# Graph attention with a layer norm: one maximum per block of queries, an eleven-slot ring, all low parts on VectorE

## What was changed

The maximum is taken once over the eight groups of a block, so it is folded, turned, reduced and spread once a block instead of twice, and the two half sums of a block become one that accumulates over eight groups in PSUM. The ring has 11 slots in place of 8. The low part goes into the same memory as the slot that it is computed from (`p_lo` and `ring` share their addresses), and its buffers are 11 instead of 2. All low parts are VectorE's; GpSimd refills a slot after the product with its low part is done. The exponentials follow the scores by 9 steps (4 before) and the products by 10 (6 before). The mask comes in pieces of one group, not of two, and the steps of the work at a block's end have moved.

```diff
 GB = KT // GK
-CG = GB // 2
+RING = 11
 NG = NB * GB
 VW = D + 2
 EW = D + 2
 ES = 2
 EO = D + 4
 OW = D + 1
-LAG_EXP = 4
-LAG_PV = 6
+LAG_EXP = 9
+LAG_PV = 10
 STEPS = NG + LAG_PV
...
-    ring = sb("ring", [P, GB, GW], FP32)
+    with ExitStack() as early:
+        ring = sb("ring", [P, RING, GW], FP32, early)
+    p_lo = sb("p_lo", [P, RING, GW], F32R)
     p_hi = sb("p_hi", [P, 2, GW], F32R)
-    p_lo = sb("p_lo", [P, 2, GW], F32R)
     top = sb("top", [P, GW], FP32)
-    part = sb("part", [P, QT, OW], FP32)
...
-            def mask_piece(b, m):
-                if b >= NB:
-                    return
-                sp.wait_ge(masked, GB * b + 2 * m - 2)
-                sp.dma_start(mask_in[:, m % 2], mask[b, m]).then_inc(mask_loaded[m % 2], 16)
+            def mask_group(g):
+                if g < NG:
+                    b, j = divmod(g, GB)
+                    sp.wait_ge(masked, g - 1)
+                    sp.dma_start(mask_in[:, g % 2], mask[b, j // 2][:, GW * (j % 2):GW * (j % 2 + 1)]).then_inc(mask_loaded[g % 2], 16)
...
             def spread_max(c):
                 pe.wait_ge(max_found, c + 1)
                 if c > 0:
-                    pe.wait_ge(shifted, CG * c)
+                    pe.wait_ge(shifted, GB * c)
                 for t in range(QT):
-                    own = tops[:, c // 2 % 2, t, c % 2:c % 2 + 1].broadcast_to([P, P])
+                    own = tops[:, c % 2, t, 0:1].broadcast_to([P, P])
                     last = nc.tensor.transpose(spread[:, P * t:P * (t + 1)], own, ident[:])
                 last.then_inc(max_spread, 1)
             def weigh(p, half):
-                c, i = divmod(p, CG)
+                c, i = divmod(p, GB)
                 if half == 0:
-                    pe.wait_ge(lo_ready[p % 2], p // 2 + 1)
+                    pe.wait_ge(lo_ready, p + 1)
...
-                        last = nc.tensor.matmul(o[:, 0:VW], p_lo[:, p % 2, at], v_hi[:, tile], start=False, stop=final)
+                        last = nc.tensor.matmul(o[:, 0:VW], p_lo[:, p % RING, at], v_hi[:, tile], start=False, stop=final)
...
-                chunk = t // CG - 1 if t % CG == 0 and 0 < t <= NG else None
+                chunk = t // GB - 1 if t % GB == 0 and 0 < t <= NG else None
...
             def low_parts(g):
                 dve.wait_ge(hi_ready, g + 1)
-                if g > 1:
-                    dve.wait_ge(pv_done, g - 1)
-                nc.vector.tensor_tensor(p_lo[:, 1], ring[:, g % GB], p_hi[:, 1], ALU.subtract).then_inc(lo_ready[1], 1)
+                nc.vector.tensor_tensor(p_lo[:, g % RING], ring[:, g % RING], p_hi[:, g % 2], ALU.subtract).then_inc(lo_ready, 1)
...
             def base(e):
-                dve.wait_ge(g_part_made, QT * (e + 1))
+                dve.wait_ge(self_made, QT * (e + 1))
                 for t in range(QT):
-                    nc.vector.scalar_tensor_tensor(total[:, t], e_in[:, t, ES:ES + OW], part_w[:, t, 2:3], total[:, t],
+                    nc.vector.scalar_tensor_tensor(e_in[:, t, ES:ES + OW], g_val[:], part_w[:, t, 2:3], e_in[:, t, ES:ES + OW],
                                                    ALU.mult, ALU.add).then_inc(base_made, 1)
             def add_part(c):
                 dve.wait_ge(part_taken, QT * (c + 1))
-                if c % 2 == 0:
-                    dve.wait_ge(base_made, QT * (c // 2 + 1))
-                else:
-                    dve.wait_ge(part_added, c)
-                nc.vector.tensor_tensor(total[:], total[:], part[:], ALU.add).then_inc(part_added, 1)
+                dve.wait_ge(base_made, QT * (c + 1))
+                nc.vector.tensor_tensor(total[:], total[:], e_in[:, :, ES:ES + OW], ALU.add).then_inc(part_added, 1)
...
-            for t in range(STEPS + 6):
-                i = t % CG
+            for t in range(STEPS + 8):
+                i = t % GB
                 if i == 0 and 0 < t <= NG:
-                    find_max(t // CG - 1)
+                    find_max(t // GB - 1)
                 if t < NG:
                     mask_scores(t)
                     if i > 0:
                         running_max(t)
-                    if i == CG - 1:
-                        fold_max(t // CG)
-                if i == 0 and 0 < t <= NG:
-                    shift_scores(t - 4)
-                    shift_scores(t - 3)
-                if i in (1, 2) and CG <= t < NG + CG:
-                    shift_scores(t - 3)
-                if LAG_EXP <= t < NG + LAG_EXP and t % 2 == 1:
+                    if i == GB - 1:
+                        fold_max(t // GB)
+                if LAG_EXP <= t < NG + LAG_EXP:
                     low_parts(t - LAG_EXP)
-                if (e := first_of(t, GB)) is not None:
+                if GB <= t < NG + GB:
+                    shift_scores(t - GB)
+                if (e := first_of(t, GB + 4)) is not None:
                     row_max(e)
-                if (e := first_of(t, GB + 4)) is not None:
+                if (e := first_of(t, GB + 6)) is not None:
                     base(e)
-                    add_part(2 * e)
-                if (e := first_of(t, GB + 6)) is not None:
-                    add_part(2 * e + 1)
+                if (e := first_of(t, GB + 10)) is not None:
+                    add_part(e)
+                if (e := first_of(t, GB + 11)) is not None:
                     merge(e)
-                if (e := first_of(t, GB + 8)) is not None:
+                if (e := first_of(t, GB + 12)) is not None:
                     moments(e)
-                if (e := first_of(t, GB + 9)) is not None:
+                if (e := first_of(t, GB + 14)) is not None:
                     norm_shift(e)
...
-            def global_part(e):
+            def self_part(e):
                 act.wait_ge(part_w_ready, QT * (e + 1))
-                if e > 0:
-                    act.wait_ge(normed, QT * e)
                 for t in range(QT):
-                    nc.scalar.activation(total[:, t], g_val[:], ACT.Copy, scale=part_w[:, t, 3:4]).then_inc(g_part_made, 1)
+                    own = e_in[:, t, ES:ES + OW]
+                    nc.scalar.activation(own, own, ACT.Copy, scale=part_w[:, t, 1:2]).then_inc(self_made, 1)
             def take_part(c):
-                act.wait_ge(pv_done, CG * (c + 1))
-                act.wait_ge(part_w_ready, QT * (c // 2 + 1))
+                act.wait_ge(pv_done, GB * (c + 1))
+                act.wait_ge(part_w_ready, QT * (c + 1))
                 if c > 0:
-                    act.wait_ge(part_added, c)
+                    act.wait_ge(normed, QT * c)
                 for t in range(QT):
-                    nc.scalar.activation(part[:, t], o_ps[:, t, 0:OW], ACT.Copy,
-                                         scale=part_w[:, t, c % 2:c % 2 + 1]).then_inc(part_taken, 1)
+                    nc.scalar.activation(total[:, t], o_ps[:, t, 0:OW], ACT.Copy,
+                                         scale=part_w[:, t, 0:1]).then_inc(part_taken, 1)
...
-            for t in range(STEPS + 6):
-                c = (t - LAG_PV) // CG - 1
-                if (t - LAG_PV) % CG == 0 and 0 <= c < 2 * NB:
-                    take_part(c)
+            for t in range(STEPS + 8):
+                if (e := first_of(t, GB + LAG_PV)) is not None:
+                    take_part(e)
                 if LAG_EXP <= t < NG + LAG_EXP:
                     exponentials(t - LAG_EXP)
-                if (e := first_of(t, GB + 1)) is not None:
+                if (e := first_of(t, GB + 5)) is not None:
                     part_weights(e)
-                if (e := first_of(t, GB + 10)) is not None:
+                    self_part(e)
+                if (e := first_of(t, GB + 15)) is not None:
                     normalise(e)
-                if (e := first_of(t, GB + 2)) is not None:
-                    global_part(e)
...
-            def low_parts(g):
-                pool.wait_ge(hi_ready, g + 1)
-                if g > 1:
-                    pool.wait_ge(pv_done, g - 1)
-                nc.gpsimd.tensor_tensor(p_lo[:, 0], ring[:, g % GB], p_hi[:, 0], ALU.subtract).then_inc(lo_ready[0], 1)
             def refill(g):
-                if g + GB < NG:
-                    pool.wait_ge(lo_ready[g % 2], g // 2 + 1)
-                    fill(g % GB)
+                if g + RING < NG:
+                    pool.wait_ge(pv_done, g + 1)
+                    fill(g % RING)
...
-            for slot in range(GB):
+            for slot in range(RING):
                 fill(slot)
-            for t in range(STEPS + 6):
-                if LAG_EXP <= t < NG + LAG_EXP:
-                    if t % 2 == 0:
-                        low_parts(t - LAG_EXP)
-                    refill(t - LAG_EXP)
-                if (e := first_of(t, GB + 9)) is not None:
+            for t in range(STEPS + 8):
+                if (e := first_of(t, GB + 13)) is not None:
                     inverse_std(e)
+                if LAG_PV < t <= NG + LAG_PV:
+                    refill(t - LAG_PV - 1)
```

(101 more changed lines are left out.)

## The program it belongs to

```python
lQ, lK, lV = masked_x @ Wlq, x @ Wlk, x @ Wlv + blv          # 4096 x 256 each
gQ, gK, gV = masked_x @ Wgq, x_bar @ Wgk, x_bar @ Wgv + bgv  # x_bar: mean row of x
es, eV = masked_x @ Wes, masked_x @ Wev + bev
local  = where(adj, lQ @ lK.T / 16, -1e9)                    # 4096 x 4096
m      = max(rowmax(local), gQ @ gK.T / 16, es)
le, ge, ee = exp(local - m), exp(global - m), exp(es - m)
res    = (le @ lV + ge * gV + ee * eV) / (rowsum(le) + ge + ee)
out    = layernorm(x + maximum(res, masked_x))
```

## Baseline

| | |
|---|---|
| median of 3 executions | 862.3 us (862.26 to 864.82) |
| profiled execution | 861.94 us, span of its trace 860.2 us |
| TensorE (PE) busy | 836.0 us, 97% of the span |
| VectorE (DVE) busy | 727.0 us, 85% |
| ScalarE (ACT) busy | 372.5 us, 43% |
| GpSimd (POOL) busy | 348.9 us, 41% |
| DMA | 57.92 MB, mean 67 GB/s |
| granted TensorE clock, mean | 0.99 of full |

### Profiler output for the unedited kernel

How to read it: one execution, slowest core, us unless ns; L and a number is a source line. 1 busy time by engine, 2 the same in 40 slices (tenths; PEclk the granted TensorE clock), 3 DMA queues, 4 the chain that set the end, 5 groups by cost and what they waited for, 6 DMA issues and landing times. The chain is left out here.

```text
span 860.2 us, 16466 instructions
## 1 busy us (share of the span) xinstructions
PE 836.0 (97%) x6790; PEld 826.1 (96%) x6790; DVE 727.0 (85%) x838; ACT 372.5 (43%) x508; POOL 348.9 (41%) x264
## 2 busy tenths in 40 slices
PE   8999899999999999999999999999999999999975
PEld 7898899999999999999999999999999999999974
DVE  5854697989898898989898989899898989898982
ACT  5533044454543534443545444453534354444443
POOL 5500354444444444334444434444434444443331
PEclk9999999999999999999999999999999999999988
DMA  8277210201121212102021112121110201110201
GB/s 287 87 238 267 98 50 14 86 27 50 52 61 37 75 38 68 44 26 87 25 71 41 50 38 74 38 74 37 52 60 26 87 26 52 60 51 25 63 14 37
DMA packets 40585, 57.92 MB, mean 67 GB/s; under 512 B 3520, under 2 KB 22080, under 8 KB 40512
## 3 DMA queue, kind: packets, MB, share of 16 engines
q1 hardware_dynamic: 40240, 56.64, 20.7%
q10 hardware_dynamic: 272, 0.26, 0.1%
HBM read 44.24 MB, written 12.65 MB: 66 GB/s over the span
## 5 line engine op out<-in xcount | busy, mean ns | idle before, releaser
L627 PE MATMUL s_ps<-q_in,k_hi 128*128 128x256 f32 x2048 | 373.1, 282 | 1.3 <-PEq L109 1.3
L627 PEld LDWEIGHTS s_ps<-q_in,k_hi 128*128 128x128 f32 x2048 | 315.8, 188 | 1.4 <-issue 1.4
L659 PE MATMUL o_ps<-v_hi,p_hi 128*128 128x258 f32 x1024 | 296.2, 289 | 4.2 <-ACT part L848 2.6
L661 PE MATMUL o_ps<-v_hi,p_lo 128*128 128x258 f32 x1024 | 290.0, 283 | 0.0
L660 PE MATMUL o_ps<-v_lo,p_hi 128*128 128x256 f32 x1024 | 289.2, 282 | 0.0
L627 PE MATMUL s_ps<-q_in,k_lo 128*128 128x256 f32 x1024 | 288.4, 282 | 0.0
L885 POOL TENSOR_TENSOR p_lo<-ring,p_hi 128x1024 fp32r<-128x1024 f32 x64 | 169.6, 2651 | 238.4 <-ACT p_hi L825 238.4
L825 ACT ACTIVATE p_hi<-ring 128x1024 fp32r<-128x1024 f32 x128 | 135.9, 1062 | 240.9 <-PE o_ps L661 239.7
L875 POOL MEMSET ring<- 128x1024 f32 x128 | 121.9, 955 | 246.5 <-DVE p_lo L726 186.7
L821 ACT ACTIVATE ring<-ring 128x1024 f32<-128x1024 f32 x128 | 134.9, 1054 | 185.8 <-DVE ring L720 185.3
L659 PEld LDWEIGHTS o_ps<-v_hi,p_hi 128*128 128x128 f32 x1024 | 194.7, 190 | 4.8 <-issue 2.8
(11 more groups left out here) (103 smaller groups left out, 629.3 us busy)
## 6 DMA issues: line engine op xcount, KB each, us to landing
mask_in<-in_mask SPq DMA_DIRECT2D x64, 256.0 KB, 2.8
self_values<-e_out SPq DMA_DIRECT2D x16, 260.0 KB, 3.0
e_in<-self_values SPq DMA_DIRECT2D x16, 260.0 KB, 2.7
stage<-in_xT SPq DMA_DIRECT2D x8, 512.0 KB, 6.8
stage<-in_mxT SPq DMA_DIRECT2D x8, 512.0 KB, 4.5
queries<-q_out SPq DMA_DIRECT2D x16, 256.0 KB, 3.6
q_raw<-queries SPq DMA_DIRECT2D x16, 256.0 KB, 3.0
mx_in<-in_mx SPq DMA_DIRECT2D x16, 256.0 KB, 3.6
```

The costliest lines, as they stand in the source:

```text
L627: last = nc.tensor.matmul(s_ps[:, j % 2, QB * k:QB * (k + 1)], a[:, c, at], q_in[:, b % 2, h, c], start=(n == 0), stop=(n == len(steps) - 1))
L659: nc.tensor.matmul(o[:, 0:VW], p_hi[:, p % 2, at], v_hi[:, tile], start=first, stop=False)
L661: last = nc.tensor.matmul(o[:, 0:VW], p_lo[:, p % 2, at], v_hi[:, tile], start=False, stop=final)
```

## A guess before measuring

TensorE was taken to bound the middle: 46.1 us a block plus a 1.4 us stand, 0.9 more than before, +13 us over 15 blocks. With about +2 at the start and some back in the tail, +10: 872 us, range 857 to 883.

## Measured

Change in run time: +2.6%.

The changed kernel takes 884.65 us (884.12 to 885.25), the kernel before 863.56 us in the same comparison; the ratio is 1.0257 (95% interval 1.0237 to 1.0276). It is slower by 2.6%.

The account below looks back on a forecast made before the run.

Parts of the forecast that it names:

- TensorE sets the pace and all low parts fit on VectorE if nothing waits: Middle stretch: per block 43.8 us of work for VectorE against 46.1 for TensorE, so TensorE bounds it if nothing waits.
- The merge: VectorE's merge, 1390 ns a piece in the mean, would fit in some 450 ns without GpSimd's low parts.
- VectorE stands 2.1 us a block behind the inverse deviation and the refill, and TensorE 1.4 us: Each block: GpSimd needs 1.15 us, then a 955 ns memset; the low part comes about 3.4 us later, with 2 us room.
- 0.9 us more a block, +13 us: Middle blocks: 46.1 + 1.4 = 47.5 us each, 0.9 more than before, so +13 us over 15 blocks.
- Four transposes fewer save 0.5 us a block: TensorE, each block: four of eight transposes go, at 0.12 us each, saving 0.5 us.
- The longer fill at the start adds about 2 us, the dense tail gives back some: Loop ends: VectorE takes 3.7 to 4.8 us in two scores-only steps, adding about 2; tail gain given no size.
- The room behind the low part absorbs the stand: Strongest way to the other side: VectorE's stand costs nothing, only the transposes count, ending near 856 us; no separate chance.

## Looking back

### Why the prediction was right in the middle and too low in the sum

The forecast was 872 us, 857 to 883, slower with 64 in 100. It was slower, but by 21 us and not by 10, and 884.65 us lies just outside the range.

**The main cause of the measured outcome is the order of GpSimd's program**: in one step a block the inverse deviation, which waits for VectorE's moments, stands ahead of the refill of the slot that VectorE's next mask copy writes. VectorE stands 2.05 us, TensorE 1.27 us, and a block of 256 queries takes 47.95 us instead of 46.82. With the refill alone put first the block took 46.67 us and the kernel 867.51 us, 17 us of the 21 back. The Trainium skill, page "PSUM — Partial Sum Buffer", section "Engine vs sequencer instructions", says that the queues of VectorE and GpSimd are strictly first in, first out; the trace agrees, with a refill that could have run in the last 4 of GpSimd's 8.85 idle us and did not.

**The second cause is a serial loop in the tail**, the steps behind the last scores. VectorE's program has the low part of one group ahead of the shift of the next, and low part, shift, exponential and high part on ScalarE, low part make a round of 4.58 us, where TensorE needs 2.9. With the two swapped after the last scores alone the kernel took 874.59 us, 10 us less; with both orders mended 855.38 us, under the kernel before (ratio 0.9939, 0.9921 to 0.9958).

The step of the prediction that failed is what it put down for the two ends of the loop, +2 us for the start and a gain for the tail that was given without a working (5 us, if the sum is to be +10). Measured were about -1 and +9 us. Point by point:

- *TensorE sets the pace and all low parts fit on VectorE if nothing waits*: right. With the refill first TensorE is busy 599.77 us of 600 and a block takes 46.67 us. VectorE was forecast at 43.8 us of work a block and has 537.24 us in the 12.5 blocks of 600 us, 43 us. The merge was forecast to fall to some 450 ns without GpSimd's low parts beside it and fell from a mean of 1390 (one of two at 2.30 us beside a low part, the other at 0.47) to 482 ns.
- *VectorE stands 2.1 us a block behind the inverse deviation and the refill, and TensorE 1.4 us*: right, with 2.05 and 1.27 us. *0.9 us more a block, +13 us*: 1.1 us and +15 us. The block before had been read as 46.6 us, from 103 mask copies in 600 us, and is 46.82 by their starts, so the block after missed by 0.4 us; most of that is this reading and the next term.
- *Four transposes fewer save 0.5 us a block*, at the 0.12 us of any matmul: too much. A pair of them held TensorE up by 0.14 us, so four were worth about 0.3. Even with the refill first the block is only 0.15 us shorter than before, as there a running maximum takes 2.16 us instead of 1.23 in one step of each block, beside GpSimd's subtraction of the queries' low part, and TensorE is late by 0.2 us just after it.
- *The longer fill at the start adds about 2 us, the dense tail gives back some*: wrong, and this is the step that failed. The stretch of the first 16 groups, freed of the products that moved out of it, is 1.2 us shorter, and TensorE waits 2.5 us in it where it waited 2.3. The tail, freed of the same 11.5 us of products, is 9.1 us longer. By load TensorE would set the pace there: a step has two instructions of 1.2 us for VectorE, two of 1.06 for ScalarE and 2.9 us for TensorE. But the prediction did not follow the order of the instructions across a step. Each engine is free for a part of every round, and each waits for another. With the shift put first the tail did give back some, 1.1 us.
- *The room behind the low part absorbs the stand*, the strongest way to the other side: it did not. One memset of 0.95 us more in that wait made VectorE's stand 1.01 us longer and TensorE's as much, with nothing absorbed.

The direction was right for the reason given. That the time missed the range by less than 2 us is in part luck: the start came out about 3 us better than forecast, which hides a part of a tail that was 14 us worse.

### What to carry to other kernels

In a program that runs in order, look for work that other engines wait for behind work that waits itself: an idle time of 8.85 us on an engine that is busy 20% was the key to most of a 2.6% loss, and two pieces of a program exchanged gave 17 of 21 us back. When a software pipeline gets deeper, cost its tail by following one round of dependent instructions across the engines, not by each engine's load; a round that hides in a step of 5.7 us sets the pace where the step could be 2.9. A row that puts a wait down to "issue" names nobody, so look at which of the awaited engines ended last just before it.

### What the runs showed of the hardware

With the slot that VectorE waits for filled twice, one memset of 0.95 us more in GpSimd's program, TensorE stood 2.3 us a block. Such a stand was followed, in nine blocks and not in five others, by a granted clock of 0.50 (1.2 GHz instead of 2.4) for about 3 us: the matmuls' distance went from 0.12 to 0.21 us. Where the clock fell, the next stand came 50.4 us later, and 48.9 us where it did not. After the stands of 1.27 us in the changed kernel the clock stayed at 1.00 through the middle, and a block took 47.9 us. So the last microsecond of a wait cost 1.0 us without a fall and 2.5 with one. What decides which of two equal stands is followed by a fall was not found. The Trainium skill, page "TensorE: Matmul & The Clock Gate", section "What's actually happening", says that a monitor passes half or all of the clock's pulses by how busy the array has been of late; the rows at 0.50 and 1.00 agree with the two levels.

In the kernel with the refill alone put first, VectorE's running maximum took 2.16 us instead of 1.23 when it met GpSimd's subtraction of 1.30 us, while the one at 528.00 us of the changed kernel, beside a fill with a constant (527.74 to 528.69 us), took 1.23. The Trainium skill, page "SBUF — State Buffer", section "SBUF: two separate sides", says that a VectorE instruction with two inputs in SBUF and a GpSimd instruction that reads SBUF take a shared pair of ports in turn, each for its whole length; the trace agrees in kind, with 0.93 us lost here. The merges of the kernel before show the same: one that started at 538.77 us, beside a low part of GpSimd that ended at 540.79, took 2.30 us, and the next, without one, 0.47.
